# x chunks 2 and 3 behind the gating weights, second gating row in quarters, scale row and routing scores moved in a Trainium2 layer kernel

## The chip, the cores and the metric

The kernel runs on all 8 cores of one Trainium2 chip, each core on one sequence of the batch. A core has five engines that run side by side and wait for one another by semaphores: TensorE (PE, matrix products into PSUM), VectorE (DVE), ScalarE (ACT), GpSimd (POOL) and SyncE (SP), which issues DMAs. Sixteen DMA engines move data for a core; DMAs issued by SP go through a hardware queue (q1), those issued by POOL, which cast float32 to bfloat16 on the way, through a software queue (q0). The metric is the device time in microseconds of the slowest core.

## What is computed

One adaLN layer. A conditioning vector gives six rows by `silu(c) @ wmod`: shift, scale and gate (`sa, ca, ga`) of the attention part and the same (`sb, cb, gb`) of the feed-forward part. Cut to what matters:

```python
ga = (2 * (ga >= 0) - 1) * jnp.maximum(jnp.abs(ga), 0.25)   # and gb likewise
h = _layernorm(x, axis=-1) * (1 + ca) + sa
x = x + ga * attn(h)          # 16 heads, cumulative sums over 4096 tokens
h = _layernorm(x, axis=-1) * (1 + cb) + sb
x = x + gb * ffn(h)           # light FFN for all tokens, heavy FFN for the 1024 routed ones
# attn:
num = jnp.cumsum(cross * values, axis=2) * p2e * extra + values * diag
den = jnp.cumsum(cross, axis=2) * p2e * extra + diag
out = einsum(num / den, output_weight)
# routing score of a token: s = einsum('bnd,d->bn', h, routing_token)
```

Shapes on a core: x is 4096 x 1024 float32, the attention weights 1024 x 1024, the light FFN 1024 x 512 x 1024, the heavy one 1024 x 4096 x 1024.

## The kernel before, in words

The 4096 tokens are 32 chunks of 128 rows. x stays in SBUF as one large tile, a chunk of 512 KB at a time loaded by SP (`load_x`, line 272, eight semaphores in turn). The upper 15 chunks of that tile hold weights and small tables until their x is loaded: among others the mod weights (`wmb`), and the gating row `v_GAb` with its scratch rows `v_gm`, `v_gs`.

**Start.** POOL issues casting loads in this order: eight pieces of mod weights for `sa, ca` (`wq`), small constants, the value weights `WVb` in four pieces, the gating weights `wga` in four, the output weights `OWb` in four, later `cb`, `sb` and `gb` in four each. SP loads small tables and x chunks 0 to 3 at once, chunk 4 after `ow1`, 5 after `ow2`, 6 to 13 after `ow3`, 14 to 16 after all of `wcb`, and the rest as the mod rows are computed. VectorE takes layer-norm statistics of chunks 0 to 3 (`first_stats`), ScalarE makes their inverse deviations (`first_rstd(0)`), VectorE the shifts (`first_shift(0)`), for the row groups in `ROWS`.

**Rounds.** The attention runs in 32 rounds, one per chunk c. The order on each engine is written out by hand in its program. TensorE: key projection (line 1224), first half of the value projection (1233, 1235), `key_sums` (1248), `carry_on`, second half, `heads_turn(c-1)`, transposition of chunk c+1 (`turn`, 1217), `cumulate`, `out_project(c-1)` (1277), and in rounds 3 to 8 one half of a mod row (`mod_rows`, 1205). VectorE: `gates` (961 to 967), `residual_b`, the shares of the denominators, `weighted` (1009), `own_part` (1017), `past_part` (1023), statistics of later chunks, `score` (973), `residual_a` (943). ScalarE: `exps` (502, giving `crbf`), `normed(c+1)` (488), `second_var`, `heads_out`, `turned` (495), `row_squares` (480), `row_sum` (475), `mod_copy` (566). From chunk 12 on (`NBN`) the sums and squares of the first layer norm are made on ScalarE, eight and nine rounds ahead; before that on VectorE by `STATS_AT`.

**Round 1** also computes the first gating row: TensorE `mod_rows("ga")`, ScalarE copies it from PSUM (590), VectorE bounds it (`out_gain`, by `half_gain`, 901 to 904) and multiplies it into the eight blocks of `OWb` (`out_fold`, 916). `out_project(0)` waits for each block.

**Round 5** (`MOD_AT + 2`) makes the scale row `CB1b` and `Rb` (`scale_row`, 920 and 923) ahead of `shares_close`, and then all scores that are due, 0 to 3; from there one score per round. Round 7 has `shift_row`. Rounds 8 and 9 bound the second gating row by halves (`gain_row`), and `gbb` counts them; SP waits for `gbb` ahead of chunk 31.

After round 31 follow the light FFN with the routing woven in, and the heavy FFN.

## Time and profile before

| | us |
|---|---|
| median of 3 runs | 891.04 (891.03 to 892.4) |
| the profiled execution | 891.82 |
| its span, slowest core (core 4) | 890.3 |
| spans of all cores | 883.2 to 890.3 |
| TensorE busy (matmuls) | 747.4 (84%) |
| VectorE busy | 504.6 (57%) |
| ScalarE busy | 418.3 (47%) |
| granted TensorE clock, core 4 | 0.963 of full |

The span runs from the first to the last instruction of the slowest core; some 1.5 us of the execution lie outside it. Busy shares are means over stages with different limits. Times in the rows count from the span's start on the core named. A line of a timeline ends, in brackets, with the time that the engine stood idle before it and with what released it. TensorE's clock has two levels, 1.2 and 2.4 GHz; the granted clock is given as a share of the upper one.

### The profile page before, as it was taken

What the parts mean: (1) busy time and instruction counts of PE and PEld (TensorE: products, weight loads), DVE (VectorE), ACT (ScalarE), POOL (GpSimd) and SP (SyncE); (2) the same over time, 40 slices, a digit from 0 to 9 for tenths busy, and PEclk for the clock granted to TensorE, in tenths of its full rate; (3) what the DMA queues carried; (4) which work ended last, traced back from release to release, by engine and by line L of the source; (5) the groups of instructions that cost most, each with busy time, mean ns of one, the idle gap of its engine ahead of it and who ended that gap; (6) DMA issues with size and microseconds to landing.
All of it is one profiled execution on the core that took longest, in us unless ns stands there. A gap on an engine that the chain in (4) does not pass through costs nothing.

```text
span 890.3 us, 15249 instructions; the slowest of 8 cores (883.2 to 890.3 us)
## 1 busy us (share of the span) xinstructions
PE 747.4 (84%) x4600; PEld 372.2 (42%) x4674; DVE 504.6 (57%) x1362; ACT 418.3 (47%) x802; POOL 85.5 (10%) x140
## 2 busy tenths in 40 slices
PE   0755858899999999999568988679999999999995
PEld 0732434454555555544233333234444444444442
DVE  3337748778777788999868898886410201000010
ACT  1132246777878887777655566445134200233000
POOL 7021000001000000000101111101220001000001
PEclk9998889999999999999979899899999999999998
DMA  8999996227999800000512555443899412200113
GB/s 155 173 158 179 233 232 163 96 82 136 106 107 108 109 1 13 25 25 25 179 36 114 200 221 212 156 189 143 195 207 162 99 24 28 44 1 1 24 24 47
DMA packets 39729, 98.59 MB, mean 111 GB/s; under 512 B 5473, under 2 KB 5729, under 8 KB 39650
## 3 DMA queue, kind: packets, MB, share of 16 engines
q0 software_dynamic: 23328, 52.70, 37.9%
q1 hardware_dynamic: 16130, 44.90, 13.9%
...
## 4 chain that ended last, share of the span: by engine, by line
PE 61%; issue 10%; another core or an unknown queue 9%; DVE 9%; ACT 4%; DMA 4%; SPq 1%; DVEq 1%; ACTq 0%; POOLq 0%
PE pX L1414 6%; PE pCR L1414 6%; PE pVA L1233 5%; PE pVB L1235 5%; PE pCR L1277 5%; PE pX L1277 5%; DMA x<-x_in 4%; PE pVB L1430 3%; PE pCB L1430 3%; PE pCA L1429 3%; PE pVA L1429 3%; ACT ob L532 3%; PE pX L1351 2%; PE pT L1339 1%
## 5 line engine op out<-in xcount | busy, mean ns | idle before, releaser
L1235 PE MATMUL pVB<-WVb,hT 128*128 128x512 bf16 x256 | 98.6, 385 | 0.7 <-issue 0.6
L1233 PE MATMUL pVA<-WVb,hT 128*128 128x512 bf16 x252 | 97.1, 385 | 0.3 <-DVE big L1018 0.3
L1277 PE MATMUL pX<-OWb,ob 128*128 128x512 bf16 x256 | 64.3, 391 | 10.0 <-DVE OWb L916 8.4
L1170 DVE TENSOR_TENSOR h<-pVA,Rb 128x512 f32<-128x512 f32 x4 | 2.8, 692 | 108.9 <-PE pVB L1432 108.9
L1277 PE MATMUL pCR<-OWb,ob 128*128 128x512 bf16 x256 | 61.6, 384 | 0.0
L1414 PE MATMUL pX<-OWb,x 128*128 128x512 bf16 x253 | 60.3, 379 | 0.2
L1414 PE MATMUL pCR<-OWb,x 128*128 128x512 bf16 x249 | 59.8, 379 | 0.4
L661 ACT ACTIVATE WVb<-pX,hcol 128x512 bf16<-128x512 f32 x16 | 11.0, 688 | 89.8 <-PE pX L1414 89.8
L532 ACT ACTIVATE ob<-pX,bvF 128x128 bf16<-128x128 f32 x128 | 36.5, 368 | 25.9 <-PE pX L1261 25.9
L1277 PEld LDWEIGHTS pX<-OWb,ob 128*128 128x128 bf16 x256 | 25.1, 99 | 44.0 <-issue 16.3
L624 ACT COPY OWb<-pT 128x1024 bf16<-128x1024 bf16 x32 | 32.3, 1010 | 20.8 <-PE pT L1339 17.9
L385 POOL TENSOR_SCALAR n2g<-n2c 128x1 f32<-128x1 f32 x32 | 7.0, 218 | 361.7 <-ACT big L547 204.7
L488 ACT ACTIVATE hbf<-x,nb,rs 128x1024 bf16<-128x1024 f32 x32 | 39.7, 1239 | 3.7 <-DVE nb L871 3.7
L973 DVE SCALAR_TENSOR_TENSOR big<-x,nm,Rb 128x1024 bf16<-128x1024 f32 x32 | 40.9, 1278 | 0.7 <-DVE nm L955 0.4
L1277 PEld LDWEIGHTS pCR<-OWb,ob 128*128 128x128 bf16 x256 | 25.4, 99 | 31.2 <-issue 2.0
L1414 PEld LDWEIGHTS pX<-OWb,x 128*128 128x128 bf16 x256 | 24.9, 98 | 30.6 <-issue 0.9
L1414 PEld LDWEIGHTS pCR<-OWb,x 128*128 128x128 bf16 x256 | 25.0, 98 | 30.2
L1233 PEld LDWEIGHTS pVA<-WVb,hT 128*128 128x128 bf16 x256 | 25.3, 99 | 28.9 <-issue 2.3
L532 ACT ACTIVATE ob<-pCR,bvF 128x128 bf16<-128x128 f32 x128 | 37.1, 397 | 0.0
L1351 PE MATMUL pX<-OWb,WVb 128*128 128x512 bf16 x126 | 35.6, 431 | 1.9 <-ACT OWb L624 1.7
L1235 PEld LDWEIGHTS pVB<-WVb,hT 128*128 128x128 bf16 x256 | 25.4, 99 | 27.4 <-issue 1.8
L1120 DVE TENSOR_TENSOR OWb<-pT,hcol 128x1024 bf16<-128x1024 bf16 x4 | 4.9, 1220 | 55.5 <-PE pT L1376 55.5
...
## 6 DMA issues: line engine op xcount, KB each, us to landing
x<-x_in SPq DMA_DIRECT2D x32, 512.0 KB, 10.8
y<-x SPq DMA_DIRECT2D x32, 512.0 KB, 3.6
x<-wmod POOLq DMA_DIRECT2D x24, 512.0 KB, 50.4
...
WVb<-WV POOLq DMA_DIRECT2D x4, 512.0 KB, 41.3
```

The costliest lines, as they stand in the source:

```text
L488: e.activation(T["hbf"], xrow(T, c), AF.Identity, bias=T["nb1"][:, c:c + 1], scale=T["rs1"][:, c:c + 1]).then_inc(S["hn"], 1)
L532: e.activation(T["outT"][:, b * 128:(b + 1) * 128], bank[:, (b % 4) * 128:(b % 4 + 1) * 128], AF.Identity, bias=T["bvF"][:, b:b + 1]).then ...
L624: e.copy(T["hTg"][g % 2].rearrange("p (k n) -> p k n", k=8)[:, :, t * 128:(t + 1) * 128], T["pT"].rearrange("p (k n) -> p k n", k=8)).then ...
L661: e.activation(T["gTh"][b], T["w1ps"][b % 2], AF.Gelu, bias=T["hb1c"][:, b:b + 1]).then_inc(S["h_gel"], 1)
L973: e.scalar_tensor_tensor(T["jkD"], xrow(T, c), T["nm"][:, c:c + 1], T["Rb"], ALU.add, ALU.mult, accum_out=T["s_sb"][:, c:c + 1]).then_inc( ...
L1233: e.matmul(T["pVA"], T["hT"][:, j * 128:(j + 1) * 128], T["WVb"][:, j * 1024: j * 1024 + 512], start=(j == 0), stop=(j == 7))
L1235: m = e.matmul(T["pVB"], T["hT"][:, j * 128:(j + 1) * 128], T["WVb"][:, j * 1024 + 512: (j + 1) * 1024], start=(j == 0), stop=(j == 7))
L1277: m = e.matmul(T[bank], T["outT"][:, j * 128:(j + 1) * 128], T["OWb"][:, j * 1024 + half * 512: j * 1024 + half * 512 + 512], start=(j == ...
L1351: m = e.matmul(T["w1ps"][b % 2], T["v_lw1b"][:, j * 512 + b * 128: j * 512 + (b + 1) * 128], T["hTg"][g % 2][:, j * 512:(j + 1) * 512], st ...
L1414: m = e.matmul(T["w1ps"][b % 2], T["v_hw1b"][:, at: at + 128], T["hTg"][j][:, s * 512:(s + 1) * 512], start=(s == 0), stop=(s == 7))
L1429: e.matmul(pa, lhs, T["v_hw2b"][:, b * 1024: b * 1024 + 512], start=(b == 0), stop=False)
L1430: e.matmul(pb, lhs, T["v_hw2b"][:, b * 1024 + 512:(b + 1) * 1024], start=(b == 0), stop=False)
```

## The change

- x chunks 2 and 3 are asked for after the gating weights (`wga`) have landed, instead of right at the start. Their statistics move from ahead of round 0 into round 1, between `weighted` and the first gating row; the first row group is split in two, and its second `first_shift` stands between the halves of `out_gain`. On ScalarE the copies of the gating row and the new `first_rstd(1)` stand ahead of `normed(2)`.
- The second gating row is bounded in four pieces of 256 columns, in rounds 8 to 11, instead of two pieces of 512 in rounds 8 and 9. `gbb` counts to 4.
- `scale_row` moves from ahead of `shares_close` to behind the statistics at the end of round 5.
- Scores are made by a table: one in round 5, two each in rounds 6, 7 and 8, then one.
- ScalarE's sums and squares follow tables: chunk 12 is summed in round 4 instead of 3, 13 in 5, 14 and 15 in 6, and squares one round later than before, up to chunk 15; from chunk 16 on as before.

```diff
--- before.py
+++ after.py
@@ -32,7 +32,7 @@
 PRE_AT = 23
 NBN = 12
 NGRP = NCH // 4
-ROWS = ((0, 4), (4, 6), (6, 8)) + tuple((n, n + 4) for n in range(8, NCH, 4))
+ROWS = ((0, 2), (2, 4), (4, 6), (6, 8)) + tuple((n, n + 4) for n in range(8, NCH, 4))
 GROUP_OF = tuple(g for g, (a, b) in enumerate(ROWS) for _ in range(a, b))
 
 
@@ -275,7 +275,10 @@
     e.dma_start(T["trigp"], T["trigF"]).then_inc(S["consts_sp"], 16)
     e.dma_start(T["v_rr"], T["c_rrow"]).then_inc(S["consts_sp"], 16)
     e.dma_start(T["v_ncr"], T["c_ncrow"]).then_inc(S["consts_sp"], 16)
-    for c in range(4):
+    for c in range(2):
+        load_x(c)
+    e.wait_ge(S["wga"], 64)
+    for c in range(2, 4):
         load_x(c)
     e.wait_ge(S["ow1"], 16)
     load_x(4)
@@ -300,7 +303,7 @@
     e.wait_ge(S["folded"], 8)
     for c in range(NEARLY + 8, NCH - 1):
         load_x(c)
-    e.wait_ge(S["gbb"], 2)
+    e.wait_ge(S["gbb"], 4)
     load_x(NCH - 1)
     e.dma_start(T["hcol"], T["lghgF"]).then_inc(S["rt_lg"], 16)
     def spill(n):
@@ -467,16 +470,19 @@
         e.wait_ge(S["act"], act.n)
         e.activation(rs, rs, AF.Exp, scale=T["kcol"][:, 3:4]).then_inc(S["ln_rs"], 1)
 
-    def row_sum(n):
+    def row_sum(n, squares):
         e.wait_ge(S["x", n % NXS], 16 * (n // NXS + 1))
+        if squares:
+            e.wait_ge(S["ln_sq"], squares)
+        if n > NBN:
+            e.wait_ge(S["ln_sum"], n - NBN)
+        e.activation(T["jkB"], xrow(T, n), AF.Identity, accum_out=T["ms"][:, n:n + 1]).then_inc(S["ln_sum"], 1)
+
+    def row_squares(n, sums):
+        e.wait_ge(S["ln_mu"], n + 1 - NBN)
+        e.wait_ge(S["ln_sum"], sums)
         if n > NBN:
             e.wait_ge(S["ln_sq"], n - NBN)
-        e.wait_ge(S["ln_sum"], n - NBN)
-        e.activation(T["jkB"], xrow(T, n), AF.Identity, accum_out=T["ms"][:, n:n + 1]).then_inc(S["ln_sum"], 1)
-
-    def row_squares(n):
-        e.wait_ge(S["ln_mu"], n + 1 - NBN)
-        e.wait_ge(S["ln_sum"], n + 1 - NBN)
         e.activation(T["jkB"], xrow(T, n), AF.Square, bias=T["nmu"][:, n:n + 1],
                      accum_out=T["ssq"][:, n:n + 1]).then_inc(S["ln_sq"], 1)
 
@@ -575,6 +581,11 @@
         exps(c)
         if c in RSTD_AT:
             first_rstd(RSTD_AT[c])
+        if c == 1:
+            for half, bank in enumerate(("pX", "pCR")):
+                e.wait_ge(S["ga_mm"], half + 1)
+                e.copy(T["v_GAb"][:, half * 512:(half + 1) * 512], T[bank]).then_inc(S["ga_ev"], 1)
+            first_rstd(1)
         late = PRE_AT < c <= PRE_AT + NPRE
         if c + 1 < NCH:
             normed(c + 1)
@@ -584,10 +595,6 @@
             second_var(c - 3)
         if c == 20:
             second_rstd(0)
-        if c == 1:
-            for half, bank in enumerate(("pX", "pCR")):
-                e.wait_ge(S["ga_mm"], half + 1)
-                e.copy(T["v_GAb"][:, half * 512:(half + 1) * 512], T[bank]).then_inc(S["ga_ev"], 1)
         if c > 0:
             heads_out(c - 1)
         if late:
@@ -596,10 +603,10 @@
             turned(c + 1)
         if late:
             second_var(c - 3)
-        if NBN <= c + 8 < NCH:
-            row_squares(c + 8)
-        if NBN <= c + 9 < NCH:
-            row_sum(c + 9)
+        for n in SQUARES_AT[c]:
+            row_squares(n, sum(map(len, SUMS_AT[:c])))
+        for n in SUMS_AT[c]:
+            row_sum(n, sum(map(len, SQUARES_AT[:c + 1])))
         if MOD_AT <= c < MOD_AT + 6:
             mod_copy(c - MOD_AT)
     second_var(NCH - 3)
@@ -608,7 +615,7 @@
     second_var(NCH - 1)
     second_rstd(1)
     e.wait_ge(S["s1"], NCH)
-    e.wait_ge(S["gbb"], 2)
+    e.wait_ge(S["gbb"], 4)
     e.activation(T["GBb2"], T["h2x"], AF.Copy, scale=2.0).then_inc(S["gb_ev"], 1)
     e.wait_ge(S["es_in"], 1)
     e.activation(T["es"], T["tF"], AF.Exp).then_inc(S["es"], 1)
@@ -789,9 +796,18 @@
 TRIG_BANKS = (("pVA", "pVB"), ("pCA", "pCR"))
 MOD_AT = 3
 STATS_AT = [[], [], [4, 5], [6, 7], [8, 9], [10, 11]] + [[] for _ in range(6, NCH)]
-RSTD_AT = {3: 1, 4: 2, 6: 3}
-for _g in range(4, len(ROWS)):
-    RSTD_AT[4 * (_g - 2)] = _g
+EARLY_SHIFT = (3,)
+RSTD_AT = {3: 2, 4: 3, 6: 4}
+for _g in range(5, len(ROWS)):
+    RSTD_AT[4 * (_g - 3)] = _g
+
+SCORE_AT = [[] for _ in range(NCH)]
+for _n in range(NCH - 2):
+    SCORE_AT[max(_n + 2, MOD_AT + 2 + (_n + 1) // 2)].append(_n)
+SUMS_AT = [[], [], [], [], [12], [13], [14, 15]] + [[c + 9] if c + 9 < NCH else [] for c in range(7, NCH)]
+SQUARES_AT = [[], [], [], [], [], [12], [13], [14, 15]] + [[c + 8] if c + 8 < NCH else [] for c in range(8, NCH)]
+
+GAIN_AT = {8: (0,), 9: (1,), 10: (2,), 11: (3,)}
 
 PRE_POPS = 36
 SLOT_POPS = 2
@@ -874,7 +890,7 @@
             e.wait_ge(S["ln_mu"], b - NBN)
             e.tensor_tensor(nb, T["nmu"][:, a:b], rs, ALU.mult).then_inc(S["ln_nb"], 1)
 
-    for c in range(4):
+    for c in range(2):
         first_stats(c)
     first_shift(0)
     e.wait_ge(S["pev"], 4)
@@ -898,16 +914,17 @@
     e.wait_ge(S["p2clip"], 1)
 
     def half_gain(g):
-        e.scalar_tensor_tensor(T["v_gm"], g, -1.0, g, ALU.mult, ALU.max).then_inc(S["dve"], dve.up())
-        e.tensor_scalar(T["v_gs"], g, 0.0, 0.5, ALU.is_ge, ALU.subtract).then_inc(S["dve"], dve.up())
+        n = g.shape[1]
+        gm, gs = T["v_gm"][:, 0:n], T["v_gs"][:, 0:n]
+        e.scalar_tensor_tensor(gm, g, -1.0, g, ALU.mult, ALU.max).then_inc(S["dve"], dve.up())
+        e.tensor_scalar(gs, g, 0.0, 0.5, ALU.is_ge, ALU.subtract).then_inc(S["dve"], dve.up())
         e.wait_ge(S["dve"], dve.n)
-        e.scalar_tensor_tensor(g, T["v_gm"], 0.25, T["v_gs"], ALU.max, ALU.mult).then_inc(S["dve"], dve.up())
+        e.scalar_tensor_tensor(g, gm, 0.25, gs, ALU.max, ALU.mult).then_inc(S["dve"], dve.up())
         e.wait_ge(S["dve"], dve.n)
 
-    def out_gain():
-        for half in range(2):
-            e.wait_ge(S["ga_ev"], half + 1)
-            half_gain(T["v_GAb"][:, half * 512:(half + 1) * 512])
+    def out_gain(half):
+        e.wait_ge(S["ga_ev"], half + 1)
+        half_gain(T["v_GAb"][:, half * 512:(half + 1) * 512])
 
     def out_fold(blocks):
         for s in blocks:
@@ -930,9 +947,9 @@
                                accum_out=T["sbr_col"]).then_inc(S["dve"], dve.up())
         e.wait_ge(S["dve"], dve.n)
 
-    def gain_row(half):
-        e.wait_ge(S["mod_ev"], 5 + half)
-        half_gain(T["h2x"][:, half * 512:(half + 1) * 512])
+    def gain_row(q):
+        e.wait_ge(S["mod_ev"], 5 + q // 2)
+        half_gain(T["h2x"][:, q * 256:(q + 1) * 256])
         e.engine_nop().then_inc(S["gbb"], 1)
 
     def residual_a(c):
@@ -1041,7 +1058,6 @@
         e.wait_ge(S["rs2"], n // 16 + 1)
         e.scalar_tensor_tensor(h, h, T["rs2"][:, n:n + 1], T["SBb"], ALU.mult, ALU.add).then_inc(S["h2b"], 1)
 
-    scored = 0
     for c in range(NCH):
         ahead = STATS_AT[c][0] if STATS_AT[c] else None
         gates(c)
@@ -1058,19 +1074,21 @@
         shares_own(c)
         if c >= 2:
             second_mean(c - 2)
-        if NBN <= c + 8 < NCH:
-            first_mean(c + 8)
+        for n in SQUARES_AT[c]:
+            first_mean(n)
         if ahead is not None:
             first_merge(ahead)
+        if c in EARLY_SHIFT:
+            first_shift(RSTD_AT[c])
         shares_inverse(c)
-        if c == MOD_AT + 2:
-            scale_row()
         shares_close(c)
-        if c == 3:
-            first_shift(RSTD_AT[c])
         weighted(c)
         if c == 1:
-            out_gain()
+            first_stats(2)
+            first_stats(3)
+            out_gain(0)
+            first_shift(1)
+            out_gain(1)
             out_fold(range(0, 2))
         own_part(c)
         past_part(c)
@@ -1078,19 +1096,20 @@
             out_fold(range(2, 8))
         for n in STATS_AT[c][1:]:
             first_stats(n)
-        if c in RSTD_AT and c > 3:
+        if c in RSTD_AT and c not in EARLY_SHIFT:
             first_shift(RSTD_AT[c])
         if PRE_AT <= c < PRE_AT + NPRE:
             second_scale(c - PRE_AT)
-        while c >= MOD_AT + 2 and scored <= c - 2:
-            score(scored)
-            scored += 1
+        if c == MOD_AT + 2:
+            scale_row()
+        for n in SCORE_AT[c]:
+            score(n)
         if c >= 1:
             residual_a(c - 1)
         if c == MOD_AT + 4:
             shift_row()
-        if c in (MOD_AT + 5, MOD_AT + 6):
-            gain_row(c - MOD_AT - 5)
+        for q in GAIN_AT.get(c, ()):
+            gain_row(q)
     residual_b(NCH - 2)
     second_mean(NCH - 2)
     score(NCH - 2)
```

## Rows read from the trace of the kernel before

**Rows 1.** The cores view: span, mean granted TensorE clock.
```profile
core 2: 885.7 us, clock 0.961
...
core 4: 890.3 us, clock 0.963
```

**Rows 2.** The windows view of core 4, cut at round starts.
```profile
core 4: us, PE busy (x) PEld busy (x) DVE busy (x) ACT busy (x) POOL busy (x), PEclk, DMA share, GB/s
66.70:94.40 27.70, 16.92 (x87) 6.93 (x88) 20.43 (x35) 5.78 (x14) 2.80 (x4) 0.82 1.05 187
94.40:118.90 24.50, 21.19 (x152) 11.34 (x152) 18.59 (x55) 10.76 (x28) 0.00 (x0) 1.00 1.03 232
118.90:139.60 20.70, 12.74 (x80) 6.39 (x81) 9.40 (x29) 9.98 (x23) 0.00 (x0) 0.84 1.02 214
139.60:169.04 29.44, 24.57 (x158) 12.55 (x160) 23.93 (x63) 17.66 (x40) 0.00 (x0) 0.94 0.30 91
169.04:181.04 12.00, 11.45 (x87) 6.23 (x87) 9.08 (x26) 8.61 (x19) 0.00 (x0) 1.00 0.46 176
192.72:202.84 10.12, 9.56 (x73) 5.31 (x73) 8.03 (x24) 8.12 (x18) 0.00 (x0) 1.00 0.76 280
202.84:214.09 11.25, 9.76 (x73) 5.27 (x72) 9.57 (x28) 8.02 (x19) 4.27 (x6) 1.00 0.49 100
```

**Rows 3.** Timeline of ScalarE, core 4: start, duration, instruction, idle before.
```profile
126.57 1.06 ACT L475 ACTIVATE big<-x 128x1024 bf16<-128x1024 f32 x1 [11.06 <-DMA x<-x_in]
```

**Rows 4.** Timeline of TensorE, core 4, rounds 1, 4 and 6.
```profile
72.74 0.38 PE L1205 MATMUL pX<-x 128*128 128x512 bf16 x1 [0.43 <-DMA x<-wmod]
...
128.56 0.17 PE L1248 MATMUL pTOT<-crbf,Ub 128*128 128x16 bf16 x1 [7.34 <-ACT crbf L502]
...
159.31 0.17 PE L1248 MATMUL pTOT<-crbf,Ub 128*128 128x16 bf16 x1 [1.55 <-ACT crbf L502]
```

**Rows 5.** Timeline of VectorE, core 4, rounds 1 and 2.
```profile
75.40 0.69 DVE L901 SCALAR_TENSOR_TENSOR x<-x 128x512 f32<-128x512 f32 x1 [1.57 <-ACT x L590]
...
79.52 2.36 DVE L916 SCALAR_TENSOR_TENSOR OWb<-OWb,x 128x1024 bf16<-128x1024 bf16 x2 [0.17 <-DVE x L904]
...
103.09 1.28 DVE L850 BATCH_NORM_STATS2 bn<-x 128x6 f32<-128x512 f32 x2
```

**Rows 6.** Timeline of VectorE, core 4, round 5.
```profile
144.13 0.63 DVE L920 TENSOR_SCALAR CB1b<-CB1b 128x1024 f32<-128x1024 f32 x1
...
144.93 1.23 DVE L923 TENSOR_TENSOR Rb<-h,CB1b 128x1024 f32<-128x1024 f32 x1 [0.17 <-DVE CB1b L920]
...
151.81 1.28 DVE L973 SCALAR_TENSOR_TENSOR big<-x,nm,Rb 128x1024 bf16<-128x1024 f32 x1
```

**Rows 7.** DMA issues, core 4, around 78.9 us: chunk 4.
```profile
x<-x_in SPq DMA_DIRECT2D x1, 512.0 KB, 8.8
```

**Rows 8.** DMA issues, core 4, around 87.4 us: chunk 7.
```profile
x<-x_in SPq DMA_DIRECT2D x1, 512.0 KB, 13.4
```

**Rows 9.** DMA issues, core 4, around 88.9 us: chunk 8.
```profile
x<-x_in SPq DMA_DIRECT2D x1, 512.0 KB, 17.6
```

**Rows 10.** DMA queues, core 4, 20 to 33 us.
```profile
q0 software_dynamic: 441, 1.62, 74.6%
q1 hardware_dynamic: 280, 1.01, 26.8%
```

**Rows 11.** Timeline of TensorE, core 2, round 1.
```profile
72.54 0.38 PE L1205 MATMUL pX<-x 128*128 128x512 bf16 x1 [0.63 <-DMA x<-wmod]
```

**Rows 12.** Timeline of VectorE, core 2, rounds 1, 2 and 7.
```profile
75.20 0.69 DVE L901 SCALAR_TENSOR_TENSOR x<-x 128x512 f32<-128x512 f32 x1 [1.76 <-ACT x L590]
...
95.60 0.18 DVE L961 TENSOR_TENSOR kk<-pTOT,p1s 128x16 f32<-128x16 f32 x1 [3.18 <-PE pTOT L1226]
...
164.66 0.18 DVE L961 TENSOR_TENSOR kk<-pTOT,p1s 128x16 f32<-128x16 f32 x1 [2.08 <-PE pTOT L1226]
```

**Rows 13.** DMA issues, core 2, around 79.1 us: chunk 4.
```profile
x<-x_in SPq DMA_DIRECT2D x1, 512.0 KB, 10.4
```

## The prediction

> **What bounds the kernel now.** I read the cores view first. Core 4 is the slowest, 890.3 us; core 2 ends at 885.7 us at nearly the same clock [rows 1]. So a gain counts only if the slowest core has it, and a core that loses can become the slowest. All numbers below are of core 4 unless core 2 is named; the other six lie between these two in the times that matter here.
>
> Then the windows view, cut where a round's key projection starts on TensorE [rows 2]. A round without a mod row takes 10.12 us, one with a mod row (rounds 3 to 8) 12.00 us, and in both TensorE is busy nearly throughout. Everything beyond that is a stall. Round 1 lasts 27.70 us, rounds 2 and 3 together 24.50, round 4 20.70, rounds 5 and 6 together 29.44 and round 10 11.25. What ends these stalls is in the timelines. In round 1 TensorE waits for the gating weights until 72.74 us [rows 4], VectorE then starts the first gating row at 75.40 and the eight folds of OWb at 79.52 [rows 5], and the first output projection needs all eight. In round 4 TensorE waits 7.34 us for `crbf` [rows 4], since ScalarE had stood 11.06 us in `row_sum(12)` until chunk 12 landed [rows 3]. In round 6 it waits 1.55 us for `crbf` [rows 4]: VectorE was late with the gates, having done the scale row (0.63 and 1.23 us) and four scores of 1.28 us each, one after another, in round 5 [rows 6]. From round 12 on nothing in this change is at work.
>
> **Part 1, the first gating weights.** Chunks 2 and 3 leave the DMA queues until `wga` is complete. From 20 to 33 us the hardware queue moved 1.01 MB of x and took 26.8% of 16 engines, which is 3.5 us [rows 10]. Two chunks are 1.05 MB, so the casting DMAs can get at most 3.6 us ahead; I take 3.0, as part of that share was overlap (both queues sum to 101.4%). The gating weights land at 72.7 - 3.0 = 69.7 us. TensorE's own work comes forward as well, since the value weights ahead of them do, so this is no new wait for it.
>
> But chunks 2 and 3 are asked for only then, at 69.7 us, and the moved code makes VectorE wait for both (`first_stats(2)`, `first_stats(3)`) *before* `out_gain(0)`. Everything behind that wait is queued on VectorE: the gating row, the eight folds, `own_part(1)` and `past_part(1)`. TensorE's first output projection waits for the folds. On ScalarE `first_rstd(1)` and `normed(2)` wait too, and behind them `heads_out(0)` and `turned(2)`. So the landing of chunk 3 sets round 1. The trace has no x chunk asked for at that moment. The nearest rows: chunk 4, asked for alone while the casting queue is full, landed 8.8 us after issue [rows 7]; chunk 7, right behind chunk 6, took 13.4 us [rows 8]; chunk 8, third in that burst, took 17.6 us [rows 9]. Chunk 3 is second of a pair, so I take 13.4, with 8.8 and 17.6 as ends. It lands at 69.7 + 13.4 = 83.1 us. Its two half statistics take 1.28 us [rows 5] and the merge about 0.2, so `out_gain(0)` starts at 84.6, where it started at 75.40: 9.2 us later, and 9.4 with the small `first_shift(1)` put between the halves. Gating row and folds are the same work. **Round 2 starts at 94.4 + 9.4 = 103.8 us.** Taken by itself this part is a loss of 9.4 us.
>
> **Part 2, the sum of chunk 12 one round later.** `row_sum(12)` goes from the end of round 3 to the end of round 4, and 13 to 15 follow. Rounds 2 and 3 keep their own order (24.50 us), so round 4 starts at 128.3 us, after chunk 12 has landed (126.6 us [rows 3]), and its sum runs some 11 us after that, at the round's end. The 7.34 us of wait is gone, and with it the lower clock of that round (0.84 mean [rows 2]). Round 4 then takes 12.0 us, as round 7 does, and round 5 starts at 140.3 us, against 139.6. The two parts cancel on this core: the wait for chunk 12 is replaced by the wait for chunk 3. Next in line would be the mod weights, which were there by round 3's end before (118.9 us) and have more time now. Chunks 14 and 15 are summed in round 6, one extra sum there of 1.06 us [rows 3]; ScalarE is busy 17.66 of 29.44 us in rounds 5 and 6, so it hides; without that cover it costs 1.3 us.
>
> **Part 3, the scale row and the scores.** In round 5 the scale row stood ahead of `shares_close`, so it held up `weighted`, then the cumulation and the projection. It now runs after the round's other work, and one score follows instead of four. Round 5 takes 12.0 us. After it VectorE still has the scale row (2.2 us with its waits) and one score (1.4 with its read-back) beyond its usual work, with chunk 11's statistics (1.5) ahead. That is nearly what four scores and one statistic were (7.1 us after `past_part`, now 5.1), but counted against a round that ends earlier, so round 6 still stalls by about the 1.55 us it shows now. I take 13.2 us for it. Rounds 5 and 6: 25.2 us against 29.44, **4.2 us less**. The three scores saved there return in rounds 6, 7 and 8, one extra each, 1.4 us of VectorE in rounds of 12.0 where it is busy 9.08 [rows 2]. I cost them at nothing; without that cover 1.4 us each.
>
> **Part 4, the second gating row.** Two halves took 79.52 - 75.40 = 4.1 us for the first gating row [rows 5], 2.06 each. A half at the end of round 9 made round 10 last 11.25 instead of 10.12 us, 1.1 us [rows 2]. A quarter is not in the trace: between 1.03 (half of 2.06) and 2.06 us. I take 1.2, near the lower end, as 512 columns take 0.69 us and 1024 take 1.28 [rows 5, 6], nearly in proportion. Being 0.9 us shorter, it nearly ends the stall: **1.0 us less** in round 10. There are now four such places, rounds 8 to 11; if each still cost 0.3 us, the part would gain nothing. SP's waits on `gbb` of 4 instead of 2 delay chunk 31 by two rounds, which nothing needs until round 22.
>
> **The sum.** Core 4: 890.3 + 0.7 - 4.2 - 1.0 = 885.8 us. Core 2 fares otherwise, since its chunk 12 came early. Its gating weights landed at 72.5 us [rows 11], so 69.5 after; its chunk 4 took 10.4 us [rows 13] where core 4's took 8.8, so chunk 3 takes 13.4 + 1.6 = 15.0 and lands at 84.5; `out_gain(0)` starts at 86.0, not 75.20 [rows 12], 11.0 us later with the shift. Its gates of round 2 go from 95.60 [rows 12] to 106.6, plus 24.5 + 12.0 + 25.2 gives 168.3 us for the gates of round 7, which were at 164.66 [rows 12]. That is 3.6 later, 1.0 comes back in round 10: 885.7 + 2.6 = 888.3 us. **Core 2 becomes the slowest, and the span falls by 2.0 us only.** The median stands at 891.04 where this span is 890.3, so it becomes 889.0 us, 0.2% less. (0.2%, 1.8 us, is about what a measurement of this kernel can tell from no change.)
>
> **Rival 1, the two chunks land fast.** If both land as chunk 4 did, 8.8 us after issue (10.4 on core 2), chunk 3 comes 4.6 us sooner. Round 4 would then start at 123.7 us, still behind the mod weights, so it all counts: 889.0 - 4.6 = 884.4 us. For it: at that moment no other x is queued, while chunk 7 had chunk 5 ahead. Against: they are two, and 0.5 MB at 1.01 MB in 13 us is not quick [rows 10]. Chance 0.23. The Trainium skill (DMA: Bandwidth & Descriptors, Queues, rings and completion order) says an engine round-robins between queues and drains a whole packet, typically 9 to 17 descriptors, before it switches; a chunk has 8 rows for each of 16 engines and would go in one or two turns, which by that rule speaks for this rival. The 13.4 us of chunk 7 speak against it.
>
> **Rival 2, slower than before: they land late.** VectorE's wait decides. If chunk 3 takes chunk 8's 17.6 us instead of 13.4, all cores lose 4.2 us more: 893.2 us. From 15.4 us on (13.4 + 2.0) core 2 ends later than core 4 did. For it: four loads of OWb and eight of the mod weights wait in the casting queue. Chance 0.19.
>
> **Rival 3, VectorE overfull in rounds 6 to 11.** The extra scores and quarters each push the gates past their slack, 0.5 us in each of six rounds: 3 us given back, 892 us, no change. Against it: VectorE is idle 1.7 to 2.9 us in the rounds of 10 to 12 us [rows 2]. Chance 0.14.
>
> **How the numbers follow.** My forecast has 0.44, and holds 887.5 to 890.5; its lower two thirds are faster by over 0.2% (under 889.3), the rest same. Faster: 0.23 + 0.29 = 0.52. Same: 0.15 + 0.14 = 0.29. Slower (over 892.8): 0.19. The range takes in the ends of the landing, 884.4 and 893.2: 884.0 to 893.5.
>
> **What would show it.** Right: round 2 starts near 104 us on core 4, with VectorE idle before the statistics of chunks 2 and 3 until DMA x; no DMA wait of ScalarE before `row_sum(12)`; rounds 5 and 6 together near 25 us; round 10 near 10.2 us; another core than 4 slowest. Wrong: round 2 before 98 us, or a new wait for x or mod weights in rounds 3 to 5.

## The result, and the profile after

The changed kernel is slower, not faster: 894.14 us median against 891.87 for the kernel before, measured beside it on the same chip, a ratio of 1.0025 (95% interval 1.0014 to 1.0037). The forecast was 889.0 against 891.04, a ratio of 0.998; the range reached to 893.5. Two of the changed kernel's 16 executions, of 933.93 and 992.85 us, were slow ones in which one die ran at a lower clock, and the ratios here leave such executions out. The profiled execution of the changed kernel spans 892.9 us on its slowest core, and that core is core 2, as forecast. In the 14 executions that the ratio uses, core 2 was the slowest in four, core 7 in three and other cores in seven, so that it was core 2 is partly luck.

The cores view after (before: [rows 1]):

```profile
core 0: 886.6 us, clock 0.965
core 1: 888.7 us, clock 0.957
core 2: 892.9 us, clock 0.958
...
core 4: 891.7 us, clock 0.955
```

Seven of the eight cores now show a mean granted clock of 0.955 to 0.959 (core 0 has 0.965). Before, the lowest clocks were core 2's 0.961 and core 4's 0.963 [rows 1]. Hold on to this: nearly half of core 4's miss lies behind round 31, in a stretch with a lower clock.

The timeline of VectorE after, core 4, round 1 and the gates of rounds 9, 10 and 31 (before: [rows 5]); L919 and L922 are in `half_gain`, L933 in `out_fold`, and L978 is the first instruction of `gates`:

```profile
80.68 1.28 DVE L866 BATCH_NORM_STATS2 bn<-x 128x6 f32<-128x512 f32 x2 [7.93 <-DMA x<-x_in]
83.53 1.29 DVE L866 BATCH_NORM_STATS2 bn<-x 128x6 f32<-128x512 f32 x2 [1.26 <-DMA x<-x_in]
85.05 0.67 DVE L919 SCALAR_TENSOR_TENSOR x<-x 128x512 f32<-128x512 f32 x1
...
89.19 2.36 DVE L933 SCALAR_TENSOR_TENSOR OWb<-OWb,x 128x1024 bf16<-128x1024 bf16 x2 [0.17 <-DVE x L922]
...
190.32 0.42 DVE L919 SCALAR_TENSOR_TENSOR x<-h2x 128x256 f32<-128x256 f32 x1
...
191.68 0.18 DVE L978 TENSOR_TENSOR kk<-pTOT,p1s 128x16 f32<-128x16 f32 x1 [0.21 <-DVE h2x L922]
...
202.27 0.18 DVE L978 TENSOR_TENSOR kk<-pTOT,p1s 128x16 f32<-128x16 f32 x1 [0.20 <-DVE h2x L922]
...
419.68 0.17 DVE L978 TENSOR_TENSOR kk<-pTOT,p1s 128x16 f32<-128x16 f32 x1
```

Round 1 first. VectorE stands 7.93 and then 1.26 us for the two chunks of x, and the gating row starts at 85.05 us, where it started at 75.40 [rows 5]. The folds follow at 89.19 instead of 79.52. The gating weights themselves are there in time. TensorE after, core 4:

```profile
71.05 1.89 PE L1224 MATMUL pX<-x 128*128 128x512 bf16 x8
```

The wait for them [rows 4] is gone. On core 4 TensorE comes to them 1.7 us sooner (72.74 - 71.05); on cores 1, 2 and 7 it still waits 0.5 to 0.8 us for them. Round 1 also begins sooner, as was expected of the value weights: its gates come 2.5 us earlier on the mean of the eight cores. All this was traded for 9.2 us of waiting on VectorE, and TensorE stands even longer, until ScalarE has normalised chunk 2 behind those statistics. Core 4:

```profile
88.95 1.01 PE L1236 MATMUL pT<-idb,hbf 128*128 128x128 bf16 x8 [12.20 <-ACT hbf L494]
```

The DMA issues of core 4, first in the window that holds both chunks, then in one that holds chunk 3 alone:

```profile
x<-x_in SPq DMA_DIRECT2D x2, 512.0 KB, 10.9
...
x<-x_in SPq DMA_DIRECT2D x1, 512.0 KB, 12.2
```

SyncE's timeline, core 4 and then core 2, has the moment at which it starts to ask for them:

```profile
70.85 18.90 SPq L272 DMA_DIRECT2D x<-x_in  x9
```

```profile
72.39 19.35 SPq L272 DMA_DIRECT2D x<-x_in  x9
```

Then the quarters. Ahead of the gates of rounds 9 and 10, VectorE waits for its own `h2x`, so each quarter stands right in front of them. The last row, of round 31, is the end of what follows in a fixed rhythm: I call everything from it on the tail (the rest of round 31, the feed-forward part and the output).

The windows view of core 4 after, cut some 0.6 us ahead of the gates of each round, the first 1.4 us (before: [rows 2], cut at the key projection; where VectorE is late with the gates, as in round 10 before, the two cuts lie 2.1 us apart):

```profile
65.90:104.89 38.99, 18.80 (x87) 7.51 (x86) 23.01 (x42) 6.31 (x16) 2.79 (x4) 0.66 1.05 214
104.89:128.97 24.08, 21.64 (x153) 11.31 (x150) 18.49 (x55) 10.76 (x28) 0.00 (x0) 0.98 1.03 239
128.97:141.45 12.48, 11.51 (x82) 6.10 (x81) 9.46 (x28) 7.80 (x19) 0.00 (x0) 1.00 0.89 160
141.45:166.59 25.14, 23.21 (x162) 12.16 (x161) 21.47 (x59) 18.93 (x42) 0.00 (x0) 1.00 0.30 92
166.59:179.02 12.43, 12.09 (x91) 6.52 (x90) 10.08 (x28) 9.86 (x22) 0.00 (x0) 1.00 0.59 170
179.02:191.09 12.07, 11.73 (x81) 6.07 (x80) 10.37 (x32) 9.50 (x22) 0.00 (x0) 1.00 0.00 1
191.09:201.68 10.59, 10.23 (x75) 5.38 (x73) 8.90 (x28) 8.25 (x19) 0.00 (x0) 1.00 0.88 242
201.68:212.68 11.00, 10.04 (x73) 5.31 (x72) 8.91 (x28) 8.02 (x18) 0.00 (x0) 1.00 0.17 57
```

Round 1 has grown, rounds 2 and 3 are nearly as they were (24.08 us for 24.50), round 4 has lost its stall (12.48 us for 20.70), and rounds 5 and 6 take 25.14 us for 29.44. To see what is left, I read the first gates of several rounds off VectorE's timelines of both kernels, core 4 and core 2. The last column is the span minus the gates of round 31.

```
                  gates of round, us                       tail
               2       5       7      12      31   span
core 4 before  95.0   140.2   169.6   224.8   421.1  890.3  469.2
core 4 after  105.5   142.0   167.2   223.9   419.7  891.7  472.0
core 2 before  95.6   135.2   164.7   219.9   416.2  885.7  469.5
core 2 after  107.5   143.8   169.0   225.7   421.4  892.9  471.5
```

At round 31 core 4 is still 1.4 us ahead of the kernel before. It ends 1.4 us behind. No instruction that the change adds or moves runs after round 31, and yet the tail is 470.6 to 472.0 us on seven cores (465.8 on core 0), where before it was 466.4 to 469.5 us.

### The profile page after: what moved, and what is told of

Its sections match the earlier page's. It is cut to its first block, busy times and chain, and to the rows that moved or that the text cites. A ratio compares the mean times of both kernels' runs of the same rounds, so it can differ in the third digit from the quotient of the medians.

```text
span 892.9 us, 15363 instructions; the slowest of 8 cores (886.6 to 892.9 us)
## 1 busy us (share of the span) xinstructions
PE 757.7 (85%) x4674; PEld 371.8 (42%) x4674; DVE 505.1 (57%) x1369; ACT 418.5 (47%) x804; POOL 85.6 (10%) x140
## 4 chain that ended last, share of the span: by engine, by line
PE 49%; DVE 17%; issue 14%; another core or an unknown queue 12%; DMA 3%; ACT 1%; SPq 1%; DVEq 1%; ACTq 0%; POOLq 0%
PE pX L1433 6%; PE pCR L1433 6%; PE pVA L1252 3%; PE pVB L1254 3%; PE pCA L1448 3%; PE pVA L1448 3%; PE pCR L1296 3%; PE pCB L1449 3%; PE pVB L1449 3%; PE pX L1296 3%; DMA x<-x_in 3%; DVE cvt L1026 2%; DVE cvt L1027 1%; PE pCR L1370 1%
## 5 line engine op out<-in xcount | busy, mean ns | idle before, releaser
L1296 PEld LDWEIGHTS pX<-OWb,ob 128*128 128x128 bf16 x256 | 24.8, 98 | 41.3 <-issue 12.4
L1254 PEld LDWEIGHTS pVB<-WVb,hT 128*128 128x128 bf16 x256 | 25.2, 99 | 27.0 <-issue 1.1
L501 ACT COPY hT<-pT 128x1024 bf16<-128x1024 bf16 x32 | 33.8, 1057 | 5.4 <-PE pT L1236 5.4
L1139 DVE TENSOR_TENSOR OWb<-pT,hcol 128x1024 bf16<-128x1024 bf16 x4 | 4.9, 1220 | 55.5 <-PE pT L1395 55.5
```

Source lines behind the costliest of these rows:

```text
L501: e.copy(T["hT"], T["pT"]).then_inc(S["hTe"], 1)
L1254: m = e.matmul(T["pVB"], T["hT"][:, j * 128:(j + 1) * 128], T["WVb"][:, j * 1024 + 512: (j + 1) * 1024], start=(j == 0), stop=(j == 7))
L1296: m = e.matmul(T[bank], T["outT"][:, j * 128:(j + 1) * 128], T["OWb"][:, j * 1024 + half * 512: j * 1024 + half * 512 + 512], start=(j == ...
```

## The experiments

Three theories were at issue. A: VectorE's wait for chunk 3 is the whole loss of part 1, and the moved sums and scale row are gains. B: the scores and quarters give back in rounds 7 to 11 what rounds 5 and 6 save. C: the feed-forward part is longer for a reason that hangs on when it starts, not on what the change does there. Ratios below are against the kernel before on the same chip. Its own median was between 887.2 and 891.9 us from chip to chip, so ratios, not times, are compared across chips. The starting times in the traces differ as well: in two traces of the changed kernel, from two chips, the gates of round 2 come 105.1 and 102.5 us after the start on the mean of the eight cores. Where two traces are of one chip, I say so.

**The changed kernel without part 1.** Chunks 2 and 3 are asked for at the start again:

```diff
-    for c in range(2):
-        load_x(c)
-    e.wait_ge(S["wga"], 64)
-    for c in range(2, 4):
+    for c in range(4):
         load_x(c)
...
         if c == 1:
-            first_stats(2)
-            first_stats(3)
             out_gain(0)
-            first_shift(1)
             out_gain(1)
```

> The changed kernel with one part undone: x chunks 0 to 3 are asked for at the start again, their statistics stand ahead of round 0, and the first row group is one again. All else is as changed. Theory A (the wait for chunk 3 cancels the rest): VectorE no longer stands 7.9 and 1.3 us for x in round 1, so round 2 starts near 95 us instead of 105 (core 4), rounds 4 to 6 keep their gain, and round 7 starts near 157 us instead of 167: about 10 us less than the changed kernel, 881 to 885 us. Rival B (the time is set further on, by the feed-forward part's lower clock): round 7 comes 10 us sooner but the part after the attention grows as it did in the changed kernel (some 3 us), 884 to 887 us. Rival C (chunk 12 is the next limit): ScalarE waits for chunk 12 at the end of round 4 or TensorE for the mod weights in round 3, and half of the 10 us is lost: 888 us.

Measured: ratio 0.9902 (0.9882 to 0.9922), 879.82 us against 887.63. Cores view and VectorE's timeline, core 4:

```profile
core 4: 876.2 us, clock 0.974
```

```profile
94.48 0.17 DVE L974 TENSOR_TENSOR kk<-pTOT,p1s 128x16 f32<-128x16 f32 x1 [2.81 <-PE pTOT L1238]
...
408.80 0.17 DVE L974 TENSOR_TENSOR kk<-pTOT,p1s 128x16 f32<-128x16 f32 x1
```

On core 4 the gates of round 2 are 11.0 us earlier than in the changed kernel, and those of round 31 10.9 us earlier: whatever part 1 costs at round 2 stays to round 31. The two traces are of different chips, though. Against the next run, which has part 1 and is of the same chip, the gates of round 2 are 9.8 us earlier on core 4 and 7.5 us on the mean of the eight cores (95.2 against 102.8 us). This version beats both kernels.

**Part 1 alone, in the kernel before.** Same lines as above, put into the old kernel.

```diff
+    e.wait_ge(S["wga"], 64)
+    for c in range(2, 4):
         load_x(c)
...
-            out_gain()
+            first_stats(2)
+            first_stats(3)
+            out_gain(0)
+            first_shift(1)
+            out_gain(1)
```

> The kernel before with the one part alone: x chunks 2 and 3 asked for behind the gating weights, with the new order of statistics, gating row copies and shifts in round 1. Scores, scale row, gating row halves and ScalarE's sums as before. Theory A: round 2 starts 10 us later (near 105 us on core 4). Chunk 12 has landed when ScalarE comes to its sum at the end of round 3, so that wait goes and round 4 gets shorter by itself; round 5 starts near 142 us as in the changed kernel (140 before), then rounds 5 and 6 keep their 29 us. Slower than before by 1 to 4 us: 893 to 896 us. If the wait for chunk 12 remains as long as before, theory A is wrong on what replaces what, and it is 9 us slower.

Measured: ratio 1.0049 (1.003 to 1.0069), 4.4 us more. On core 4 the gates of round 2 come at 104.3 us and those of round 5 at 141.6, against 140.2 before: ScalarE no longer waits for chunk 12, since round 3 ends later than it lands. Alone, the new wait stands in for the old one and costs less than half of what it costs beside part 2. The timeline of VectorE, core 4:

```profile
104.31 0.18 DVE L964 TENSOR_TENSOR kk<-pTOT,p1s 128x16 f32<-128x16 f32 x1 [3.18 <-PE pTOT L1233]
```

**Part 2 alone, the sums moved by a round, in the kernel before.**

```diff
+SUMS_AT = [[], [], [], [], [12], [13], [14, 15]] + [[c + 9] if c + 9 < NCH else [] for c in range(7, NCH)]
...
-        if NBN <= c + 9 < NCH:
-            row_sum(c + 9)
+        for n in SUMS_AT[c]:
+            row_sum(n, sum(map(len, SQUARES_AT[:c + 1])))
```

> The kernel before with ScalarE's sums and squares of chunks 12 to 15 one round later, alone. Theory A: the 11 us that ScalarE stood for chunk 12 at the end of round 3 go, TensorE's 7.3 us of wait in round 4 too, and round 4 takes 12.5 instead of 20.7 us on core 4: 6 to 8 us less than before, 884 to 886 us. Rival: the next thing that lands late is the end of the mod weights for round 5 (TensorE then waits for DMA in round 5) or chunk 12 at the end of round 4: half of it is lost, 888 us.

Measured: ratio 0.9947 (0.9927 to 0.9967), 4.7 us less. VectorE's timeline, core 4, rounds 4 and 5:

```profile
119.11 0.18 DVE L967 TENSOR_TENSOR kk<-pTOT,p1s 128x16 f32<-128x16 f32 x1 [3.01 <-PE pTOT L1232]
...
131.58 0.18 DVE L967 TENSOR_TENSOR kk<-pTOT,p1s 128x16 f32<-128x16 f32 x1 [1.62 <-PE pTOT L1232]
```

Round 4 takes 12.4 to 12.5 us on every core. This is a pure gain of its own: it takes away what differed most between the cores (round 4 was 13.2 to 20.7 us long before, by the landing of chunk 12). From its gates of round 7 to those of round 12 it takes 55.2 us, as before (55.2).

**The statistics behind the folds.** The chunks are still asked for late, but VectorE does the gating row and the folds first.

```diff
         if c == 1:
-            first_stats(2)
-            first_stats(3)
             out_gain(0)
-            first_shift(1)
             out_gain(1)
             out_fold(range(0, 2))
+            first_stats(2)
+            first_stats(3)
+            first_shift(1)
```

> The changed kernel with the statistics of chunks 2 and 3 and their shift moved behind the first gating row and the first two folds, so that VectorE does this work while the chunks travel. Theory A: the gating row starts near 73.5 us, the two folds end near 80, the statistics end near 85 as now, then own and past part and six folds: the folds end near 94 instead of 101 us, round 2 starts some 6.5 us sooner, and all of it reaches the end: 4 to 6.5 us less than the changed kernel, 887 to 890 us. Rival (ScalarE and TensorE are held by the transposition of chunk 2 as well): nothing is gained, since the projection waits for it anyway; round 2 starts within 2 us of the changed kernel.

Measured: ratio 1.0007 (0.9996 to 1.0019). VectorE's timeline, core 4:

```profile
77.50 1.29 DVE L866 BATCH_NORM_STATS2 bn<-x 128x6 f32<-128x512 f32 x2 [0.38 <-DMA x<-x_in]
80.78 1.29 DVE L866 BATCH_NORM_STATS2 bn<-x 128x6 f32<-128x512 f32 x2 [1.69 <-DMA x<-x_in]
...
88.37 6.89 DVE L933 SCALAR_TENSOR_TENSOR OWb<-OWb,x 128x1024 bf16<-128x1024 bf16 x6
```

The wait for x is down from 9.2 to 2.1 us, and the gates of round 2 come at 99.8 us for 105.5. Part of this is only an earlier start of round 1 in this trace. The other six folds still stand behind chunk 3, and so does ScalarE's `normed(2)`. The first two experiments are of the same chip, and on the mean of the eight cores the gates of round 2 come at 95.2 us without part 1, at 100.2 here and at 102.8 with part 1 as in the change. So of 7.5 us, 2.5 were the order of VectorE's work; 5.0 remain and come with the late request itself. The tail is 470.7 to 471.8 us on seven cores, so the ratio shows less of the gain than round 2 does.

**The chunks asked for a little earlier**, behind the last value weights instead of the gating weights:

```diff
-    e.wait_ge(S["wga"], 64)
+    e.wait_ge(S["wv3"], 16)
```

> The changed kernel with SP waiting for the last value weights instead of the gating weights before it asks for chunks 2 and 3; their statistics stay where the change put them. Theory A (the landing of chunk 3 behind the gating weights is the whole price of this part): the request goes out near 53 us, both chunks land by 66, before VectorE comes to them at 73. No wait for x in round 1. Gating weights land at 72.5 as in the kernel before. Round 2 starts at 97 to 99 us (three microseconds of statistics are now inside round 1), 7 us sooner than changed; total 6 to 8 us less than the changed kernel, ratio to before 0.993 or less. Rival (it is the order of VectorE's and ScalarE's work in round 1 and not the landing): round 2 starts later than 101 us.

Measured: ratio 0.9955 (0.9939 to 0.9971). Timelines of VectorE and TensorE, core 4:

```profile
70.28 1.27 DVE L866 BATCH_NORM_STATS2 bn<-x 128x6 f32<-128x512 f32 x2
71.97 1.29 DVE L866 BATCH_NORM_STATS2 bn<-x 128x6 f32<-128x512 f32 x2
...
76.36 0.69 DVE L919 SCALAR_TENSOR_TENSOR x<-x 128x512 f32<-128x512 f32 x1 [2.79 <-ACT x L587]
```

```profile
72.29 3.30 PE L1224 MATMUL pX<-x 128*128 128x512 bf16 x8 [3.45 <-DMA x<-wmod]
```

VectorE waits for no x, TensorE waits for the gating weights again, and the gates of round 2 come at 97.2 us. On the mean of the eight cores they come at 98.7 us; on the same chip it is 104.5 us with the chunks asked for as in the change and 96.6 with all four at the start (the two runs that follow). So 5.8 of 7.9 us were the landing behind the gating weights, and 2.1 remain. This kernel too has the long tail, 471.0 to 471.9 us on seven cores, some 3 us more than the short one. By an estimate, 3 of 888 us, the ratio would be 0.992 without it, where 0.993 or less was expected.

**The second gating row in halves**, all else as changed:

```diff
-GAIN_AT = {8: (0,), 9: (1,), 10: (2,), 11: (3,)}
+GAIN_AT = {8: (0,), 9: (1,)}
```

> The changed kernel with the second gating row bounded in two halves again, in rounds 8 and 9, and the semaphore counted to 2. Scores two per round as changed. Theory A (the quarters cost more than they save): each of the three short rounds 9 to 11 with a quarter takes 10.6 instead of 10.1 us, so four quarters cost about as much as two halves; with halves the gates of round 12 come 0 to 1 us sooner, seen from round 7 (56.7 us as changed, 55.2 in the kernel before with one score per round), and the total is the same within 1 us. Rival (the quarters do what they are for): with halves behind two scores in round 8, round 9 stalls by 1.5 us and round 10 by 1.1, and it takes 57.5 us or more from round 7 to round 12, 1 us slower than the changed kernel.

Measured: ratio 0.9989 (0.9979 to 0.9998). The windows view, core 4, rounds 7 to 9:

```profile
166.41:178.84 12.43, 12.09 (x91) 6.55 (x90) 10.06 (x28) 9.88 (x22) 0.00 (x0) 1.00 0.49 170
178.84:191.60 12.76, 12.42 (x84) 6.36 (x83) 11.06 (x32) 9.72 (x22) 0.00 (x0) 1.00 0.00 1
191.60:202.90 11.30, 10.21 (x74) 5.42 (x73) 9.46 (x28) 8.02 (x18) 0.00 (x0) 1.00 0.88 269
```

From the gates of round 7 to those of round 12 it takes 56.7 us with halves and 56.7 with quarters, on the mean of the eight cores. Quarters shorten rounds 8 and 9 by 0.7 us each (12.76 to 12.07 and 11.30 to 10.59) and lengthen rounds 10 and 11 together by 1.4: nothing is gained. With halves *and* one score per round, as in the sums-alone kernel, it takes 55.2, and with part 1 alone 55.5. So of what theory B says, 1.2 to 1.5 us are the second score per round, and nothing is the gating row. No run moved the scores alone; this is what is left when the other parts are taken off.

**Halves, a round later, without part 1**: `GAIN_AT = {9: (0,), 10: (1,)}` on top of the first experiment.

> The version of the first call that asks for chunks 2 and 3 at the start (0.990 of the kernel before), with the second gating row in two halves in rounds 9 and 10, behind the rounds of two scores. Theory A: round 8 loses a quarter's 1.4 us, rounds 10 and 11 stall by 1.1 us each; from round 7 to 12 it takes 56 to 56.7 us, so 0 to 0.7 us less than that version: ratio to the kernel before 0.989 to 0.990. Rival: the halves collide with the row sums' group in round 8 or later and it is 1 us slower than that version.

Measured: ratio 0.9908 (0.9885 to 0.9931); from the gates of round 7 to those of round 12 it takes 56.8 us on core 4. No better than quarters, and within the interval of the first experiment.

**Six additions ahead of the feed-forward part.** Six additions on VectorE whose result nothing needs are put between the last round and the feed-forward part of the changed kernel. They take 1.6 us in the trace, of which 0.7 go into a wait for ScalarE that stood there before:

```diff
+    for _ in range(6):
+        e.tensor_scalar(T["run"], T["run"], 1.0, None, ALU.add).then_inc(S["dve"], dve.up())
+        e.wait_ge(S["dve"], dve.n)
```

> The changed kernel with six idle additions on VectorE after the last score, some 1.7 us that nothing needs, ahead of the routing and of the folds of the feed-forward weights. In the changed kernel seven of eight cores took 470.6 to 472.0 us from the last round's gates to the end, with TensorE granted 0.80 to 0.82 of its clock from 590 to 620 us; the kernel before took 466.4 to 469.5 with 0.94 or more there, and the version with early chunks 467 to 468. Theory P (it hangs on where in time the feed-forward part falls against the clock's own changes): with this delay the tail changes by something other than 1.7 us, on several cores, perhaps downwards. Rival Q (the tail of the changed kernel is what it is for another reason): it grows by 1.7 us on all cores, 472.5 to 473.5.

Measured: ratio 1.0008 (0.9992 to 1.0024), less than the changed kernel's 1.0025, though the two intervals overlap. The tail is 467.8 to 469.2 us on all eight cores, some 3 us *shorter* than after, with more work in it. The windows view, 590 to 620 us, core 4: the kernel before, the changed kernel, and the changed kernel with six additions:

```profile
590.00:620.00 30.00, 25.41 (x147) 11.37 (x147) 23.55 (x53) 17.21 (x23) 3.91 (x9) 0.94 0.30 117
```

```profile
590.00:620.00 30.00, 26.19 (x139) 10.89 (x138) 20.59 (x42) 14.93 (x19) 3.63 (x9) 0.82 0.28 108
```

```profile
590.00:620.00 30.00, 26.36 (x157) 11.97 (x156) 21.92 (x46) 16.80 (x21) 3.91 (x9) 0.94 0.34 133
```

The changed kernel is granted 0.82 of full speed there, the other two 0.94, and its trace has 139 matmuls there, not 147 or 157. The timelines of VectorE show the time go at that place. First the changed kernel, then the same with six additions, core 4:

```profile
582.13 0.68 DVE L1169 TENSOR_TENSOR x<-x,pVA 128x512 f32<-128x512 f32 x1
...
591.26 0.69 DVE L1169 TENSOR_TENSOR x<-x,pCA 128x512 f32<-128x512 f32 x1 [1.65 <-PE pCB L1386]
...
613.79 0.69 DVE L1169 TENSOR_TENSOR x<-x,pVA 128x512 f32<-128x512 f32 x1 [1.24 <-PE pVB L1386]
```

```profile
582.13 0.68 DVE L1172 TENSOR_TENSOR x<-x,pVA 128x512 f32<-128x512 f32 x1
...
589.53 0.68 DVE L1172 TENSOR_TENSOR x<-x,pCA 128x512 f32<-128x512 f32 x1
...
609.74 0.69 DVE L1172 TENSOR_TENSOR x<-x,pVA 128x512 f32<-128x512 f32 x1
```

Both are at the same instruction at 582.13 us; 7.40 us of work in one take 9.13 in the other, and at 613.79 us the changed kernel is 4.05 us behind (613.79 - 609.74). So the shorter tail doesn't come from this part starting later: the two kernels stand at the same place at the same time.

**Fifteen additions**, 4.2 us, in the same place of the changed kernel:

> The changed kernel with fifteen idle additions on VectorE after the last score, some 4.2 us, where the run with six of them (1.7 us) had tails of 467.8 to 469.2 us instead of 470.6 to 472.0. Theory P (the feed-forward part's length hangs on where it falls against the clock's changes): the tail is some 4.2 us longer than the changed kernel's only by chance; with the long stretch of low clock near 600 us absent on most cores it is 470 to 472 us, shorter than 475. Rival Q (the short delay changed something else once and for all): the tail is that of the short delay plus 2.5 us on every core, 470.3 to 471.7, so the two meet here; what tells them apart is the granted clock from 590 to 620 us, which under Q stays as with the short delay (0.9 or more) and under P may fall again on some cores.

Measured: ratio 1.0057 (1.0041 to 1.0072), tails 470.1 to 474.2 us. Taking off the 4.2 us leaves 465.9 to 470.0. The window from 590 to 620 us of its longest tail (core 7, 474.2) and its shortest (core 3, 470.1):

```profile
590.00:620.00 30.00, 26.19 (x141) 10.90 (x140) 20.95 (x43) 14.90 (x19) 3.73 (x9) 0.83 0.29 113
```

```profile
590.00:620.00 30.00, 26.35 (x157) 11.56 (x156) 21.84 (x46) 16.72 (x21) 3.91 (x9) 0.94 0.34 133
```

Within one execution of one kernel, the core with 0.94 in this window has the short tail and the core with 0.83 the long one. Three cores (0, 1 and 7) have 0.82 or 0.83 here, with tails of 473.9 to 474.2 us, and four have 0.89, with 471.2 to 472.3: the low clock is back in part.

**Six additions in the kernel before:**

> The kernel before with the six idle additions (some 1.7 us) after the last score. Its tails were 466.4 to 469.5 us, with the higher clock from 590 to 620 us. Theory P: the delay can only hurt or be neutral here, since the good placing is there already: tails 467 to 472 us, and the time 0 to 4 us above the kernel before, not a fixed 1.7 on all cores. Rival Q: all cores 1.7 us longer, 468 to 471, the time 1.7 us above the kernel before.

Measured: ratio 1.0017 (1.0003 to 1.003). Tails 468.6 to 469.6 us, 466.4 to 469.5 without. There the additions cost about their own time (0.17% are 1.5 us): the gain in the changed kernel is not a virtue of the additions.

**The changed kernel, and the one without part 1, once more**, on one chip:

> The changed kernel once more, on one chip with the version of early chunks, since the medians of the kernel before differed between calls (887.6 and 891.9 us). Theory A and P: again 0.1 to 0.4% slower than the kernel before, with chunk 3 landing 12 to 15 us after it is asked for, VectorE idle before the statistics of chunks 2 and 3, and tails near 471 us on most cores. If the tails are 468 here and the time is that of the kernel before, the clock near 600 us is a matter of the chip or of chance and not of the placing.

> The version with chunks 2 and 3 asked for at the start, once more, beside the changed kernel on the same chip: 0.989 to 0.992 of the kernel before and 10 to 12 us less than the changed kernel. Less than 7 us between the two would mean that part of the difference shown so far was the chips'.

Measured: 1.0049 (1.0035 to 1.0063) and 0.9936 (0.9915 to 0.9957); medians 891.04 and 880.65 us, 10.4 us apart. Both ratios lie 0.1 to 0.2% above what was expected. In these two traces, of one chip, the gates of round 2 are 9.9 us apart on core 4 and 8.0 on the mean of the eight cores, the gates of round 31 7.7, and the tails 3.0 (470.8 against 467.8): the longer tail is more than a quarter of what part 1 costs beside the other parts. Round 1 of the changed kernel is the same as before in its shape; VectorE, core 4:

```profile
79.94 1.29 DVE L866 BATCH_NORM_STATS2 bn<-x 128x6 f32<-128x512 f32 x2 [8.11 <-DMA x<-x_in]
```

Its tails are 470.3 to 471.8 us on all eight cores, against 467.2 to 468.5 in the other. So the long tail of this kernel is no accident of one execution.

Of the theories, A holds for the larger part: part 1 costs 7.5 to 8.0 us by round 2 on the mean of the cores, and the late landing is most of it but not all (2.1 us remain where VectorE waits for no x). B holds for some 1.5 of the 4.3 us that rounds 5 and 6 save. C is taken up below.

## Why the forecast was wrong

By its own steps, against core 4 (and core 2, the slowest after):

**Part 1, the landing of chunk 3: right in its mechanism, and close in size partly by luck.** Forecast: VectorE's wait for chunk 3 sets round 1; the gating weights are there and the chunks asked for at 69.7 us, chunk 3 lands 13.4 us later, `out_gain(0)` starts at 84.6 us. Measured: asked for from 70.85 us, 12.2 us to land, and 85.05 us. The weights came less early than forecast and the chunk landed faster, and the two errors nearly cancel. On core 2 both are larger: asked for from 72.39 us instead of 69.5, and 12.7 us to land instead of 15.0. There TensorE starts on the gating weights at 72.45 us, where it started at 72.54 [rows 11]: of the 3.0 us by which they were to come sooner, next to nothing came. The Trainium skill (DMA: Bandwidth & Descriptors, Queues, rings and completion order) has an engine drain a whole packet before it switches queue. That spoke for a fast landing of 8.8 us; the 12.2 us of this trace lie nearer to the slow row. Between the folds, 9.7 us later than before, and the gates of round 2, 10.5 later, 0.8 us went that I hadn't counted. In that round the granted clock is 0.66, where it was 0.82 [rows 2]; that the clock is the reason was not tested. That part 1 "taken by itself" is a loss of 9.4 us on core 4 came out: 9.8 and 9.9 us at the gates of round 2 in the two pairs of traces of one chip. On the mean of the eight cores it is 7.5 and 8.0 us. The 10.4 us between the medians of the repeated pair hold 3.0 us of tail besides, which the forecast didn't have.

**Part 2: right.** The 7.34 us wait of round 4 is gone. Round 4 takes 12.5 us, forecast 12.0. Rounds 2 and 3 take 24.1 us, forecast 24.5: round 3 is 0.6 us shorter in every trace that has `first_shift` of round 3 ahead of `shares_inverse`, a move that the diff has and the list of the change leaves out. With a round 2 that began 1.1 us later than forecast this makes 1.1 us by round 5. Alone it brings 0.5%, more than the whole change was forecast to.

**Part 3: right in rounds 5 and 6 to a tenth** (25.14 us, forecast 25.2), **wrong in the three extra scores** "at nothing". Two of them fall in rounds 7 and 8, and with the scores moved (and the row in halves) those rounds are 0.6 and 0.9 us longer than in the sums-alone kernel: 1.5 us. My cover was a mean: VectorE busy 9.08 of 12.00 us in a round [rows 2]. That leaves no 2.9 us where the score is put. VectorE's idle time lies ahead of that, in waits for TensorE, and what is appended at the end of a round stands directly before the next gates. The gates of round 8 on VectorE, core 4, first before and then after:

```profile
181.47 0.18 DVE L961 TENSOR_TENSOR kk<-pTOT,p1s 128x16 f32<-128x16 f32 x1 [1.00 <-PE pTOT L1226]
```

```profile
179.61 0.18 DVE L978 TENSOR_TENSOR kk<-pTOT,p1s 128x16 f32<-128x16 f32 x1 [0.17 <-DVE h L946]
```

Before, VectorE stood 1.00 us for TensorE at this point; that is all the cover there was, and a score takes 1.4. After, it goes from its own last instruction straight to the gates, and round 7 is 12.43 us long with 10.08 busy.

**Part 4: wrong.** Forecast: 1.2 us for a quarter, 1.0 us less in round 10, "four such places ... if each still cost 0.3 us, the part would gain nothing". A quarter measured 191.68 - 190.32 = 1.36 us from its first instruction to the gates, since an instruction of 256 columns still takes 0.42 us, not half of 0.69. The stall I meant did shrink by 1.0 us (the 204.9 - 193.3 = 11.6 us from the gates of round 9 to those of round 10 before are 10.6 after), but the two rounds from the gates of round 10 to those of round 12 paid 1.7 (19.9 to 21.6). What the forecast kept as a bare possibility, that four places could eat up the gain of one, is what happened. From the gates of round 7 to those of round 12 it takes 56.7 us where 54.2 was forecast: 1.5 us for the scores, 1.0 for the gain that quarters don't bring. This is rival 3's mechanism, scores and quarters that push the gates past their slack, and the 2.5 us are not far from its price of 3; it had a chance of 0.14.

**"From round 12 on nothing in this change is at work": this is the step that failed most on core 4.** Rounds 12 to 31 were as before (195.8 us for 196.3), but the tail grew by 2.8 us on core 4, the largest term of its miss, and by 2.0 on core 2, where parts 3 and 4 together missed by more (2.5). No instruction changed there, so the sentence is true of the code and false of the time. TensorE's granted clock from 590 to 620 us and the tail, core by core, from the windows view and the table's two readings:

```
core                      0      1      2      3      4      5      6      7
before, clock          1.00   1.00   0.94   1.00   0.94   0.94   1.00   0.94
before, tail          466.4  467.0  469.5  467.1  469.2  468.6  467.1  468.6
after, clock           0.94   0.83   0.80   0.83   0.82   0.83   0.83   0.83
after, tail           465.8  471.0  471.5  471.8  472.0  470.8  470.6  471.1
six additions, clock   0.94   0.94   0.94   0.94   0.94   0.94   0.94   0.94
six additions, tail   469.0  468.3  467.8  469.2  468.6  468.2  468.6  468.8
```

The tail goes with the clock of that window. Over all kept traces but the one with fifteen additions, 30 of 104 cores have 0.83 or less there and tails of 470.3 to 472.0 us; the other 74 have 0.94 or more and tails of 464.9 to 469.6. The long tail is absent with six additions, without part 1 (467.1 to 468.3) and with halves for quarters (467.3 to 468.9). It comes back in part with fifteen additions. It is no property of the change's code either: part 2 alone has it on one core of eight, core 2 with 471.8 us, where the window from 590 to 620 us reads

```profile
590.00:620.00 30.00, 26.67 (x146) 11.27 (x147) 19.97 (x37) 14.14 (x18) 2.94 (x7) 0.83 0.27 106
```

Open: why the clock is lowered just there, and what in the earlier rounds decides it. Theory C is shown in one half, that the tail is longer with no change to its own code, and not in the other, that it hangs on when the tail starts. The time of the gates of round 31 doesn't decide it: core 4 has them at 419.7 us after, with a tail of 472.0, and at 420.0 with halves, with a tail of 468.8. With the chunks behind the value weights they come at 409.9 to 415.9 us and seven of eight tails are long; in the version without part 1 they come at 407.2 to 412.8 us and none is.

**The sum.** Core 4 misses its 885.8 us by 5.9: 1.1 by the gates of round 5, 2.5 in rounds 7 to 12, -0.5 in rounds 12 to 31, 2.8 in the tail. Core 2 misses its 888.3 by 4.6: its gates of round 7 came at 169.0 us, 0.7 behind the 168.3 forecast, then 2.5, -0.6 and 2.0. That core 2 would become the slowest holds for the profiled execution and four of the 14 executions above, so it is partly luck; its reason holds in the trace, as core 2 had less of round 4 to win back (14.7 us before, 12.5 after, against 20.7 and 12.5 on core 4). The time ended on rival 2's side, near its 893.2 us, but not by its mechanism: chunk 3 didn't land late.
